# Decoder layer with two attentions and a quantised feed-forward: stack transfers in two halves, and weight preparation placed in other groups

### Which function is being tuned?

```python
q, k, v = split_heads(x @ Wq + bq), ...                       # 16 heads of 16
scores = jnp.einsum('bhqd,bhkd->bhqk', q, k) / np.sqrt(HEAD_DIM) + log_pen[:, None, :, :]
ctx = jnp.einsum('bhqk,bhkd->bhqd', softmax(scores), v)
x = _layernorm(x + ctx)
x = _layernorm(x + cross_attention(x, ctx_1024, mask) @ Wo + bo)

def _weight_fake_quant(w):
    scale = jnp.max(jnp.abs(w), axis=1, keepdims=True) / QMAX
    return jnp.clip(_ste_round(w / scale), -QMAX - 1.0, QMAX) * scale
h = _act_fake_quant(silu(xq @ quant(w_gate).T) * (xq @ quant(w_up).T), clip_down)
x = _layernorm(x + h @ quant(w_down).T)                        # w_gate, w_up: 704 x 256
```

### What does the change do?

A stack is loaded in two functions, keys and queries. In a step whose jobs make the queries of a stack that the same step loads (the steps of `("s", 1, 3)` and `("c", 2, 3)`), the keys are loaded first, then those query parts are stored, the queries loaded, and the other parts stored last. In all other steps the keys are now issued ahead of the queries. The nine jobs of the gate weight, before in one step, go into `("c", 2, 0)` and `("c", 2, 1)`; the nine of the up weight, before in `("c", 2, 1)`, go into `("c", 3, 0)` and `("c", 3, 1)`.

```diff
+    gate_prep, up_prep = expand(("wprep", 0)), expand(("wprep", 1))
...
-            add(("c", b - 1, 0), fetch=[("xres", b), ("weights", 1)], tasks=[(2, 13, ("k", "c", b)), (2, 15, ("wprep", 0))])
-            add(("c", b - 1, 1), tasks=[(2, 15, ("wprep", 1))])
+            add(("c", b - 1, 0), fetch=[("xres", b), ("weights", 1)],
+                at=[(2 + 3 * k, job) for k, job in enumerate(gate_prep[0:4])], tasks=[(2, 13, ("k", "c", b))])
+            add(("c", b - 1, 1), at=[(2 + 3 * k, job) for k, job in enumerate(gate_prep[4:])])
...
-    add(("c", B - 1, 0), fetch=[("weights", 2)])
-    add(("c", B - 1, 1), at=[(5, ("v", "c", B - 1, 0))])
+    add(("c", B - 1, 0), at=[(2 + 3 * k, job) for k, job in enumerate(up_prep[0:4])], fetch=[("weights", 2)])
+    add(("c", B - 1, 1), at=[(5, ("v", "c", B - 1, 0))] + [(2 + 3 * k, job) for k, job in enumerate(up_prep[4:])])
...
-            def load_stack(n):
+            def stored(x, n):
                 kind, b, g = groups[n]
-                for x in "qk":
-                    w = qk_at[(x, kind, b, g // 2)]
-
-                    sp.wait_ge(parts_stored[w % 2], 16 * (w // 2 + 1))
+                w = qk_at[(x, kind, b, g // 2)]
+
+                sp.wait_ge(parts_stored[w % 2], 16 * (w // 2 + 1))
+
+            def load_keys(n):
...
+                stored("k", n)
                 if n >= RING:
 
                     sp.wait_ge(exp_scores, TG * (n - RING + 1))
...
                 for part, (lo, hi) in enumerate(((0, 3), (3, 5), (5, 6))):
                     k_rows = parts_d[("k", kind)][b, g // 2, part, :, h:h + GH, :]
                     sp.dma_start(KS[lo * DH:hi * DH, slot, :, :],
...
+            def load_queries(n):
...
+                stored("q", n)
+                q_rows = parts_d[("q", kind)][b, g // 2, :, :, h:h + GH, :].rearrange("a d h n -> (a d) h n")
+                for lo, hi in ((0, 3), (3, 5), (5, 6)):
+                    sp.dma_start(QS[lo * DH:hi * DH, slot, :, :], q_rows[0:(hi - lo) * DH, :, :])\
+                        .then_inc(stack_loaded[slot], 16)
+
+            def load_stack(n):
+                load_keys(n)
+                load_queries(n)
...
-                urgent = any(("low", x, groups[n][0], groups[n][1], groups[n][2] // 2) in jobs
-                             for n in s.stacks for x in "qk")
-                if urgent:
-                    store_parts(jobs)
-                for n in s.stacks:
-                    load_stack(n)
+                now = [("low", "q", *groups[n][0:2], groups[n][2] // 2) for n in s.stacks]
+                now = [job for job in now if job in jobs]
+                if now:
+
+                    for n in s.stacks:
+                        load_keys(n)
+                    store_parts(now)
+                    for n in s.stacks:
+                        load_queries(n)
+                else:
+                    for n in s.stacks:
+                        load_stack(n)
                 for what, b in s.fetch:
                     fetch(what, b)
-                if not urgent:
-                    store_parts(jobs)
+                store_parts([job for job in jobs if job not in now])
```

More of the change, by code:

```diff
@@ L505, in store_parts @@
                                      parts[:, w % 2, :, :]).then_inc(parts_stored[w % 2], 16)
-            def load_stack(n):
+            def stored(x, n):
                 kind, b, g = groups[n]
-                for x in "qk":
-                    w = qk_at[(x, kind, b, g // 2)]
-                    sp.wait_ge(parts_stored[w % 2], 16 * (w // 2 + 1))
+                w = qk_at[(x, kind, b, g // 2)]
+                sp.wait_ge(parts_stored[w % 2], 16 * (w // 2 + 1))
+            def load_keys(n):
+                kind, b, g = groups[n]
+                slot, h = n % RING, GH * (g % 2)
+                stored("k", n)
                 if n >= RING:
                     sp.wait_ge(exp_scores, TG * (n - RING + 1))
[L516 to L520, removed]
                 for part, (lo, hi) in enumerate(((0, 3), (3, 5), (5, 6))):
```

### What did one profiled run look like?

The page is one execution under the profiler, slowest core; times in us unless marked ns, Lnnn a source line. Parts: engine busy times, 40 slices in busy tenths (PEclk is TensorE's granted clock), DMA queues, the critical chain, the costliest instruction groups (busy, mean ns, idle before and its releaser), DMA issues.

```text
span 840.9 us, 10699 instructions
## 1 busy us (share of the span) xinstructions
PE 670.0 (80%) x3348; PEld 266.7 (32%) x3350; DVE 617.0 (73%) x1576; ACT 482.6 (57%) x800; POOL 329.7 (39%) x417
## 2 busy tenths in 40 slices
PE   6078879998489799998997998987784999846663
PEld 3043224433122243452233433422221243223231
DVE  2988976696399876678977665687883678538996
ACT  3215566656247968545587794545564676835543
POOL 6106757567165414655642155464213001001314
PEclk9588999999699999999999999998998899997965
DMA  3531260401412322222122223322105210000002
GB/s 99 155 120 42 93 153 24 107 19 34 107 41 67 89 65 80 79 63 65 41 78 80 60 78 79 96 84 68 48 4 124 62 45 6 3 1 0 2 0 100
DMA packets 34887, 53.85 MB, mean 64 GB/s; under 512 B 4368, under 2 KB 25872, under 8 KB 34832
## 3 DMA queue, kind: packets, MB, share of 16 engines
q1 hardware_dynamic: 32912, 51.61, 21.7%
q10 hardware_dynamic: 1920, 1.57, 1.2%
HBM read 36.91 MB, written 14.68 MB: 61 GB/s over the span
## 4 chain that ended last, share of the span: by engine, by line
PE 40%; DVE 23%; POOL 11%; ACT 9%; DMA 8%; issue 7%; SPq 2%; ACTq 0%; POOLq 0%; DVEq 0%
PE ps L1465 9%; PE ps L1441 7%; POOL probs L668 7%; PE ps L1421 7%; DVE dist L949 6%; PE ps L1408 5%; PE ps L1324 4%; ACT probs L853 4%; DMA KS<-parts_kc 2%; PE ps L1401 2%; DMA xT<-in_xT 2%; DMA QS<-mT 2%; POOL parts L699 1%; PE ps L1445 1%; PE ps L1446 1%
## 5 line engine op out<-in xcount | busy, mean ns | idle before, releaser
L1421 PE MATMUL ps<-KS,QS 96*128 96x512 bf16 x512 | 200.8, 395 | 70.9 <-DVE mx L949 34.7
L853 ACT ACTIVATE probs<-ps 128x512 f32<-128x512 f32 x256 | 149.2, 597 | 142.2 <-PE ps L1446 109.1
L668 POOL TENSOR_TENSOR probs<-probs,penT 128x512 f32<-128x512 f32 x128 | 169.7, 1345 | 127.2 <-ACT probs L853 127.2
L1441 PE MATMUL ps<-QS,KS 108*128 108x512 bf16 x512 | 199.2, 389 | 19.4 <-ACT probs L853 13.4
L949 DVE CUSTOM_DVE_ANT_0 dist<-ps,lp 128x512 bf16<-128x512 f32 x256 | 169.6, 685 | 58.3 <-PE ps L1421 54.3
L853 ACT ACTIVATE probs<-ps,mask_col 128x512 f32<-128x512 f32 x256 | 167.2, 689 | 61.6 <-PE ps L1441 58.2
L949 DVE CUSTOM_DVE_ANT_0 dist<-ps,mask_rest 128x512 bf16<-128x512 f32 x192 | 126.9, 684 | 46.8 <-PE ps L1421 46.5
L1421 PEld LDWEIGHTS ps<-KS,QS 96*128 96x128 bf16 x512 | 50.6, 99 | 219.8 <-DVE mx L949 124.8
L1441 PEld LDWEIGHTS ps<-QS,KS 108*128 108x128 bf16 x512 | 50.5, 99 | 99.0 <-ACT probs L853 64.0
L1465 PE MATMUL ps<-probs,v_s 128*32 128x512 f32 x512 | 68.6, 607 | 15.5 <-POOL probs L668 15.5
L1465 PE MATMUL ps<-probs,v_c 128*32 128x512 f32 x512 | 69.7, 617 | 0.9 <-ACT probs L853 0.9
(11 more groups left out here) (186 smaller groups left out, 948.7 us busy)
## 6 DMA issues: line engine op xcount, KB each, us to landing
parts_qs<-parts SPq DMA_DIRECT2D x8, 384.0 KB, 2.7
parts_ks<-parts SPq DMA_DIRECT2D x8, 384.0 KB, 2.9
QS<-parts_qs SPq DMA_DIRECT2D x16, 192.0 KB
KS<-parts_ks SPq DMA_DIRECT2D x16, 192.0 KB
parts_kc<-parts SPq DMA_DIRECT2D x8, 384.0 KB, 2.6
parts_qc<-parts SPq DMA_DIRECT2D x8, 384.0 KB, 2.7
QS<-parts_qc SPq DMA_DIRECT2D x16, 192.0 KB
KS<-parts_kc SPq DMA_DIRECT2D x16, 192.0 KB
```

What stands on the lines that cost most here:

```text
L668: g.tensor_tensor(probs[:, T % NP, :], probs[:, T % NP, :], penT[:, MUL_KT.index(kt), :], ALU.mult)\
L853: s_.activation(probs[:, T % NP, :], ps[:, EXP_BANKS[T % len(EXP_BANKS)], :], ACT.Exp, bias=bias)\
L1421: mm(ps[:, MAX_BANKS[(TG * n + i) % AHEAD], :], QS[0:SK, slot, j, t * P:(t + 1) * P], KS[0:SK, slot, j, :], start=True, stop=True).then_in ...
L1441: ins = mm(o, KS[0:SM, slot, j, kt * P:(kt + 1) * P], QS[0:SM, slot, j, :], start=True, stop=not logged)
```

### What were the times without the change?

| | us |
|---|---|
| median of three runs | 842.1 (839.75 to 845.77) |
| the profiled execution, its span | 842.73, 840.9 |
| PE busy | 670.0 |
| DVE busy | 617.0 |
| ACT busy | 482.6 |
| POOL busy | 329.7 |
| parts_qc store, issue to landing, median | 2.7 |
| DVE, 555 to 605 us, gate weight: reduce, scale, round and write out | 14.5 |
| DVE, 555 to 605 us, up weight: the same | 9.4 |

### Did it help?

The kernel now needs 3.3% less time.

| | before | after |
|---|---|---|
| median, us | 843.36 (839.75 to 845.77, 4 runs) | 813.65 (813.43 to 819.22, 4 runs) |
| ratio, 95% interval | | 0.9667 [0.9611, 0.9723] |
| profiled execution and its span, us | 842.73, 840.9 | 813.62, 811.8 |
| PE, DVE busy, us | 670.0, 617.0 | 665.3, 611.4 |

The kernel is 3.3% faster. The busy times fell by only about 5 us each, so most of the 29.1 us of span are idle time that went away. One execution of the experiments, the slowest with the transfers alone at 830.69 us, fell into a slower state; the ratios leave it out.

The account below looks back on a forecast made before the run. Two limits were taken to bind where the change acts: a stack's arrival and VectorE. Waits 19 us, clock 1, side work -2 and weight jobs 2 summed to 20 us saved: 822 us, range 813 to 831.

Parts of the forecast that it names:

- The two waits: TensorE's two idle stretches for cross attention key transfers, 22.8 us together; the change was to give back some 19 us.
- the wait of 10.2 us: The earlier cross attention stack wait of TensorE; hardly any of its 10.2 us was to stay.
- the one of 12.6: The later cross attention stack wait, behind the second query store; 3 us of its 12.6 were to stay.
- side work: Work hidden in TensorE's two stack waits before the change; 2 us were taken off the gain for it.
- The 3 us set aside: What was to stay of the later stack wait: queries arriving about 643 us, TensorE running dry at 640.2.
- The weight jobs: Up weight work moved from the stretch with both weight preparations to the last batch: 7 us won, 5 lost, net 2.
- the 7 us: Gain from taking the up weight's about 10 us of VectorE work out of the 50 us stretch with both preparations.
- the 5 us of cost: Charge in the last batch, where 10 us more on VectorE's 24.0 us of work in 35 would make it bind.
- The clock: TensorE restarts at a lower clock after a stack wait; removing the waits was to give 1 us more.
- The other side: Split stack late, gaining only 3 us; full VectorE costs the last batch 10 us net: 849 us, no separate chance given.

Follow-up runs that it names:

- the transfers alone: The kernel after with the nine gate and nine up jobs back where they were, leaving only the split stack transfers: 823.67 us beside 845.91, ratio 0.9723.
- the keys first alone: The kernel before with only the three key transfers of every stack issued ahead of its three query transfers: 846.74 us beside 844.01, ratio 1.0040.
- the gate jobs whole: The kernel after with all nine gate jobs back in the third batch's first cross step, up jobs left in the last batch: 818.72 us, ratio 0.9686.

### Why was the prediction right in direction and range, and which of its terms were off?

The main cause: TensorE no longer waits for the two stacks of the cross attention whose queries are made in the step before. The waits were 22.8 us in before and are 1.1 us in after. With the transfers alone they are 1.2 us, and the kernel took 823.67 us against 845.91, a ratio of 0.9723 where the whole change has 0.9667. The second cause is the weight jobs: moved alone they took the kernel to 834.32 us against 845.91, a ratio of 0.9888. The forecast was a fall of 20 us; measured were 29.7 us (843.36 to 813.65). The 813.65 us are only 0.65 us above the low end of the stated range of 813 to 831; that it held is in part luck, since a cost that the forecast did not have worked against gains that it had too low.

- The two waits. The prediction said that loading the keys ahead and waiting for one query store leaves nothing of the wait of 10.2 us and 3 us of the one of 12.6, and gives 18 us net of clock and side work. It is right in mechanism and a little low: 1.1 us of both waits is left, and the two steps are 21.3 us shorter with the transfers alone. The 3 us set aside became 1.1, because from the store's issue to the first matmul it took 6.3 us (2.55 until the queries' issue and 3.76 from there), where the prediction had counted 8. The 2 us taken off for side work did not show.
- The weight jobs. The prediction gave 7 us for the third batch's cross steps, from taking the up weight's jobs out of a stretch that VectorE nearly fills, and charged 5 us in the last batch, net 2. This is the step that failed, by size. The third batch's cross steps became 13.8 us shorter in the trace of after and 14.0 in a second one, and the last batch's steps 1.25 and 0.7 us longer. Not all of that is the move: with the transfers alone and no weight job moved, the same steps of the third batch were 6.0 us shorter too. By whole times, alone, the move was worth 1.1%, 9.5 us of 846; beside the transfers it is 0.6% (0.9667 over 0.9723), 5 us, both with intervals of about half a per cent.
- Why the 7 us were too few: the prediction counted the up jobs' time, about 10 us, discounted, and gave nothing for spreading the gate jobs over two steps. With the gate jobs put back whole in one step and the up jobs left away, the first cross step of the third batch took 27.3 us again instead of 18.7, the second 19.6 instead of 20.3, and the kernel 818.72 us. VectorE was busy for 26.27 us of that first step, and TensorE for 17.96 us of the second. The gate jobs thus left a step in which every microsecond of VectorE counted for one in which it hardly did. In the trace that is 7.9 us; of the whole time it is 2 to 5 us, within the noise of the two ratios.
- The price of a rounding. Part of VectorE's saving is that the gate's roundings got cheaper: fifteen large instructions took 11.6 us before (5.2 + 3.2 + 3.2) and 6.8 us after (2.9 + 3.9), because fewer of them stood beside GpSimd's products. The prediction took 14.5 us for preparing the gate weight and 9.4 for the same work on the up weight as they stood, without asking why the same work had two prices. But the spreading alone did not bring this: the same instructions took 6.8 us with the jobs whole in one step and only the transfers changed, and 11.3 us with the jobs spread and the transfers as before. In that last case the two steps still fell from 51.88 to 39.57 us, against 39.01 after, so the price of the roundings is not what the gain rests on. What decides whether they meet GpSimd's products stays open.
- Why the 5 us of cost were 1 to 2: before, the last batch's first three steps held 37.28 us of VectorE work in 52.10 us; after, 43.81 in 53.35. VectorE filled only the first of the three (15.31 of 16.32 us), and most of the work fell into its idle time. Against the kernel with the transfers alone, the last batch lost 2.1 us (-24.54 to -25.42 there, -30.55 to -29.30 in after). The prediction had added 10 us where the steps' own rows show 6.5.
- The clock. 1 us was given for it. The granted clock was 0.85 to 0.93 in five steps from the third batch's first cross group on and is 1.00 in them now. In the first two of them TensorE's busy time fell from 40.53 to 34.00 us, for 191 and 180 recorded matmuls, while its waits for row maxima fell from 9.3 to 1.3 us. So the clock is part of what the steps gained; how much it gave by itself was not measured apart.
- What was not foreseen: the change also turns the order of keys and queries in all the other steps. Turned alone in the kernel before, it cost 0.4% [0.08, 0.71], about 3 us; with the order turned back in the kernel after, the ratio was 0.9612, against 0.9667 and 0.9662 for the kernel after itself, which the intervals do not set apart. The cost lowered the gain, and so hid part of how much too low the other terms were. By which way it comes is open.
- The other side, a split stack that still comes late and a full VectorE in the last batch, did not come about: the ring slots were free some 19 us before the query store.

### What carries over to other kernels?

Look in the queue of the engine that issues transfers for what stands ahead of the transfer that somebody waits for: here a second store that nobody needed yet held back the six transfers of a stack, and taking it and the keys out of the way was worth 2.8%, both together. When a step is as long as one engine is busy, count all that leaves the engine at full price, and ask whether the same instruction has another length elsewhere in the trace; a differing mean is the sign of two engines in each other's way, here VectorE's roundings and GpSimd's products. Moving work from a step that one engine fills to a step that another engine fills can shorten the first by nearly all of it and lengthen the second by little: here the two together took 39.0 us with the gate jobs spread and 46.9 us with them in one step. A change of order that rides along with a split should be tried by itself: this one cost 0.4%.

### What did the runs show of the hardware?

- A VectorE `tensor_scalar` over 128x256 f32 takes 0.29 us (0.34 with a scale per row) alone and up to 1.24 us beside a GpSimd product of 1.27 us. GpSimd's product was hardly slower for it: 1295 ns as a mean with all gate jobs in the step, in the kernel before, and 1271 ns with three roundings there, in the kernel after.
- How much a step suffers from it is not set by the slots of the jobs alone. With the same gate jobs in the same slots, the first cross step of the third batch took 27.3 us in the kernels before, with the keys first alone and with the gate jobs whole, and 23.7 us with the transfers alone, where a rounding took 484 ns as a mean and not 1047. With the jobs spread it took 18.7 us in the kernel after (295 ns) and 21.6 us with the weight jobs moved alone (1167 ns).
- After the second stack wait the first matmuls took 0.61 us against 0.39 after a wait of 1.1 us: the granted clock in the 3 us behind the long wait was 0.50, the lower of its two levels (1.2 GHz), after 12.6 us in which TensorE had done nothing.
